# The network's small loads in the attention part, and the first shared tile among the last tiles of the normalisation

### Which function is being tuned?

```python
# x [1250, 768], 40000 edges
x = x + gnn(layernorm(x))     # two graph attention layers, then
                              # concat([x, out2]) @ Wu + bu
x = x + ffn(layernorm(x))
# ffn: router of 16 experts, top 4 of them (top 2 of 4 groups first):
logits = x @ router_w.T + router_b
scores = sigmoid(logits)
idx = top_k(where(group_mask, scores + corr_bias, 0), 4)
# every expert e, and the shared network twice as wide:
h = silu(x @ gWg[e] + gbg[e]) * (x @ gWu[e] + gbu[e])     # 768 -> 384
out_e = h @ gWd[e] + gbd[e]                               # 384 -> 768
shared = (silu(x @ sWg + sbg) * (x @ sWu + sbu)) @ sWd + sbd
```

### Which lines change?

The router weights, the small biases and the lower rows of Wu are loaded by the attention part; the last of these go into the tile of the down bias, which in the attention part also holds the two buffers `x0` and `out1_t[0]`. The down bias of the shared network is loaded behind all the shared weights. The rows of the first two tiles are read back at tiles 6 and 7 of the first loop. The turns and the gate product of tile 0, and the turns of tile 1, are placed among the last products of the normalisation; the router's PSUM bank moves from 2 to 3.

```diff
-        x0 = sb("x0", [P, D])
+        x0, spare = (keep["bd"][:, n * D:(n + 1) * D] for n in range(2))
...
-        out1_t = [sb(f"out1_t{b}", [P, KD, P]) for b in range(2)]
+        out1_t = [spare.rearrange("p (k n) -> p k n", k=KD), sb("out1_t1", [P, KD, P])[:, :, :]]
...
                 spread_shifts(one)
+                for n, rows in ((0, P), (1, N2 - P)):
+                    sp.dma_start(keep["b2_cols"][0:rows, n:n + 1],
+                                 a["b2"][n * P:n * P + rows].rearrange("(p o) -> p o", o=1)).then_inc(keep["b2_in"], 16)
+                sp.dma_start(keep["router"][:, :, :], a["router_w"].rearrange("(k p) e -> p k e", p=P))\
+                    .then_inc(keep["loaded"], 16)
+                sp.dma_start(keep["rb_row"][:, :], a["router_b"].partition_broadcast(P)).then_inc(keep["loaded"], 16)
+                sp.dma_start(keep["cb_row"][:, :], a["corr_bias"].partition_broadcast(P)).then_inc(keep["loaded"], 16)
                 spread_shifts(two)
+
+                sp.wait_ge(x0_turned, T)
+                sp.dma_start(x0, a["Wu"][D:D + P, :]).then_inc(keep["loaded"], 16)
+                sp.wait_ge(u_ready, 2 * T - 2)
+                sp.dma_start(spare[0:N2 - P, :], a["Wu"][D + P:D + N2, :]).then_inc(keep["loaded"], 16)
+                sp.dma_start(spare[N2 - P:N2 - P + 1, :], a["bu"].unsqueeze(0)).then_inc(keep["loaded"], 16)
...
-        wu_a, wu_b = x_row[0][:, :], x_row[1][0:REST + 1, :]
+        wu_a, wu_b = bd[:, 0:D], bd[0:REST + 1, D:2 * D]
...
-        ps_l, ps_b, ps_w = banks[:, 2, :], banks[:, 4:6, :], banks[:, 6:8, :]
+        ps_l, ps_b, ps_w = banks[:, 3, :], banks[:, 4:6, :], banks[:, 6:8, :]
...
-                sp.dma_start(wu_a, a["Wu"][D:D + P, :]).then_inc(loaded, 16)
-                sp.dma_start(wu_b[0:REST, :], a["Wu"][D + P:D + N2, :]).then_inc(loaded, 16)
-                sp.dma_start(wu_b[REST:REST + 1, :], a["bu"].unsqueeze(0)).then_inc(loaded, 16)
-                for n, rows in ((0, P), (1, REST)):
-                    sp.dma_start(b2_cols[0:rows, n:n + 1], a["b2"][n * P:n * P + rows].rearrange("(p o) -> p o", o=1))\
-                        .then_inc(b2_in, 16)
-                sp.dma_start(router[:, :, :], a["router_w"].rearrange("(k p) e -> p k e", p=P))\
-                    .then_inc(loaded, 16)
-                sp.dma_start(rb_row[:, :], a["router_b"].partition_broadcast(P)).then_inc(loaded, 16)
-                sp.dma_start(cb_row[:, :], a["corr_bias"].partition_broadcast(P)).then_inc(loaded, 16)
...
-                    if b == 0:
-                        down_bias(b, a["sbd"])
                     pieces(range(PIECES), b * PIECES, a["sWg"][:, cols], a["sWu"][:, cols], a["sWd"][cols, :])
+                sp.wait_ge(lower_ready, T)
+                down_bias(0, a["sbd"])
...
-                turn_out2(0)
-                for t in range(T + 2):
-                    if t + 1 < T:
-                        turn_out2(t + 1)
-                    if t < T:
-                        lower(t)
-                    if 1 <= t <= T:
-                        turn_xh(t - 1)
-                    if t >= 2:
-                        route(t - 2)
...
-                        pe.wait_ge(xh_t_out, T)
-                        pe.wait_ge(logits_out, T)
+                        pe.wait_ge(o_turned_out, T - 1)
...
-                for r in range(2):
-                    turn(r, r, 0, 16)
-                    turn(r, r, 1)
+                turn_out2(0)
+                for t in range(T - 1):
+                    turn_out2(t + 1)
+                    lower(t)
+                    if t >= 1:
+                        turn_xh(t - 1)
+                    if t >= 2:
+                        route(t - 2)
+                lower(T - 1)
+                turn(0, 0, 0, 16)
+                turn_xh(T - 2)
+                route(T - 3)
+                turn(0, 0, 1)
                 pe.wait_ge(piece_cut, KD)
                 pe.wait_ge(x_lo_ready, 2)
                 widen(0, 0, 0, ps_g[0], gate_ready)
+                turn_xh(T - 1)
+                turn(1, 1, 0, 16)
+                route(T - 2)
+                turn(1, 1, 1)
+                route(T - 1)
+                pe.wait_ge(xh_t_out, T)
                 widen(0, 0, 1, ps_u[0], up_ready)
+                pe.wait_ge(logits_out, T)
...
                 for t in range(T + 2):
                     b = t % 2
+                    if t == T:
+                        round_rows(0, 0, 0)
                     if t < T:
...
+                    if T - 4 <= t < T - 2:
+                        act.wait_ge(xh_stored[b], 16)
+                        load_rows(b, xh_dram, b)
+                    if t == T:
+                        round_rows(0, 0, 1)
+                        load_rows(0, xh_dram, 2)
+                round_rows(1, 1, 0)
+                round_rows(1, 1, 1)
+                load_rows(1, xh_dram, 3)
                 act.wait_ge(logits_out, T)
                 act.wait_ge(x1_stored, 16 * T)
                 nc.scalar.activation(scores[:, :, :], logits[:, :, :], ACT.Exp, scale=-1.0).then_inc(exp_ready, 1)
...
-                for b in range(2):
-                    load_rows(b, xh_dram, b)
                 load_base(0, x1_dram, 0, 0)
-                for b in range(2):
-                    round_rows(b, b, 0)
-                    round_rows(b, b, 1)
-                    load_rows(b, xh_dram, 2 + b)
                 silu(0)
...
+                    if t == T:
+                        rest_of_rows(0, 0, 0)
+                        rest_of_rows(0, 0, 1)
+                    if t == T + 1:
+                        rest_of_rows(1, 1, 0)
+                        rest_of_rows(1, 1, 1)
...
+                        if isinstance(v, int) and v == 0:
+                            dve.wait_ge(bd_in[0], 16)
...
-                dve.wait_ge(exp_ready, 1)
-                for r in range(2):
-                    rest_of_rows(r, r, 0)
-                    rest_of_rows(r, r, 1)
                 dve.wait_ge(piece_cut, KD)
                 bias_gate(0, 0, 0)
                 inside(0, 0, 0)
...
+            held(tokens, "bd", [P, 2 * D])
+            held(tokens, "router", [P, KD, EXPERTS])
+            held(tokens, "rb_row", [P, EXPERTS])
+            held(tokens, "cb_row", [P, EXPERTS])
+            held(tokens, "b2_cols", [P, 2])
+            for name in ("loaded", "b2_in"):
+                keep[name] = tokens.enter_context(nc.semaphore(name))
```

More of the change, by code:

```diff
@@ L724, in normalise @@
                         act.wait_ge(x0_turned, t)
-                    nc.scalar.activation(x0[:, :], acc[:, t, :], ACT.Identity, bias=x_shift[:, t:t + 1],
+                    nc.scalar.activation(x0, acc[:, t, :], ACT.Identity, bias=x_shift[:, t:t + 1],
                                          scale=x_rstd[:, t, 0:1]).then_inc(x0_ready, 1)
@@ L1122, in network @@
         acc, h2, ident, ones, eps = keep["acc"], keep["h2"], keep["ident"], keep["ones"], keep["eps"]
+        bd = keep["bd"]
         place_i, mix, tile_expert, ends_i = (keep[n] for n in ("place_i", "mix", "tile_expert", "ends_i"))
@@ L1135, in network @@
         bu = sb("bu", [P, 2 * I])
-        bd = sb("bd", [P, 2 * D])
         x_row = [sb(f"x_row{b}", [P, D]) for b in range(2)]
@@ L1151, in network @@
                 widened[:, :, :].rearrange("p w n -> p (w n)").rearrange("p (k n) -> p k n", k=KD)]
[L1152 to L1156, removed]
+        router, b2_cols, rb_row, cb_row = (keep[n] for n in ("router", "b2_cols", "rb_row", "cb_row"))
         logits = sb("logits", [P, T, EXPERTS])
@@ L1231, in network @@
         ps_plan = banks[:, 0, 0:2 * TE]
-        loaded = sem("loaded_c")
-        b2_in = sem("b2_in")
+        loaded, b2_in = keep["loaded"], keep["b2_in"]
         masks_made = sem("masks_made")
@@ L1437, in cut_pieces @@
                         else:
-                            if not isinstance(turns, int) or turns != 1:
+                            if not isinstance(turns, int) or turns >= SHARED:
                                 pool.wait_ge(bd_in[b], 16 * (biases - b))
@@ L1697, in _, with load_rows, round_rows @@
                     act.nop().then_inc(y_stored[b], 16 * AHEAD)
+                def load_rows(b, dram, at):
+                    act.dma_start(x_row[b][:, :], dram[ds(at * P, P), :]).then_inc(x_in[b], 16)
+                def round_rows(r, b, part):
+                    act.wait_ge(turned, AHEAD + 2 * r + part + 1)
+                    nc.scalar.copy(x_hi[b][:, 3 * part:3 * part + 3, :], ps_x[:, 0:I]).then_inc(x_hi_ready, 1)
                 for t in range(T + 2):
                     b = t % 2
+                    if t == T:
+                        round_rows(0, 0, 0)
                     if t < T:
@@ L1729, in _ @@
                 act.wait_ge(xh_stored[1], 16 * (T // 2))
[L1731 to L1736, removed]
                 def round_inner(v):
@@ L1827, in norm, with rest_of_rows @@
                                             ALU.mult).then_inc(xh_ready, 1)
```

(9 more changed lines are left out.)

### Where does the old version spend its time?

One profiled execution on the slowest core, in us unless ns is written; L12 is line 12 of the kernel. 1 busy time (PEld: TensorE's weight loads), 2 busy tenths in 40 slices (PEclk: granted clock), 3 DMA queues, 4 the chain that ended last, 5 costly groups with the idle time before them and its releaser, 6 DMA issues. The chain is left out here.

```text
span 1549.8 us, 24052 instructions
## 1 busy us (share of the span) xinstructions
PE 1278.5 (82%) x7020; PEld 1131.2 (73%) x7021; DVE 897.6 (58%) x1690; ACT 508.5 (33%) x1008; POOL 582.2 (38%) x483
## 2 busy tenths in 40 slices
PE   5877768879997597977788997589799999999970
PEld 3433335569997485767778997589799999999970
DVE  5888888778867683726565343133344444444445
ACT  5777851167763383321111111011111111111110
POOL 4000000000000001830005645898897871556885
PEclk9999989989999798979899999689899999999995
DMA  5577100201000102861227957666676662554558
GB/s 192 224 296 296 62 21 0 69 5 63 2 1 1 69 1 79 299 211 71 82 92 278 401 198 272 186 219 218 199 233 214 224 223 84 179 193 162 172 177 301
DMA packets 100774, 242.86 MB, mean 157 GB/s; under 512 B 11681, under 2 KB 45355, under 8 KB 99948
## 3 DMA queue, kind: packets, MB, share of 16 engines
q1 hardware_dynamic: 67532, 137.53, 26.6%
q10 hardware_dynamic: 26784, 73.15, 13.1%
q0 software_dynamic: 6400, 31.46, 5.9%
HBM read 156.32 MB, written 85.78 MB: 156 GB/s over the span
## 5 line engine op out<-in xcount | busy, mean ns | idle before, releaser
L1445 POOL TENSOR_TENSOR w_lo<-raw,w_hi 128x768 fp32r<-128x768 f32 x162 | 298.7, 1844 | 180.8 <-PE banks L1603 95.5
L1603 PE MATMUL banks<-w_hi,x_hi 128*128 (+1 forms) x828 | 299.2, 361 | 47.5 <-POOL w_lo L1445 41.0
L1736 ACT CAST x_hi<-banks 128x384 fp32r<-128x384 f32 x140 | 67.3, 481 | 687.9 <-PE banks L1590 211.3
L1603 PE MATMUL banks<-w_lo,x_hi 128*128 (+1 forms) x828 | 286.2, 346 | 0.0
L1603 PE MATMUL banks<-w_hi,x_lo 128*128 (+1 forms) x828 | 286.0, 345 | 0.0
L850 PE MATMUL banks_a<-h,weights 128*128 128x194 f32 (+1 forms) x1200 | 185.1, 315 | 27.4 <-DVE weights L994 26.8
L850 PEld LDWEIGHTS banks_a<-h,weights 128*128 128x128 f32 x1200 | 182.6, 195 | 33.5 <-DVE weights L994 28.8
L1603 PEld LDWEIGHTS banks<-w_hi,x_hi 128*128 128x128 f32 x828 | 163.4, 197 | 49.1 <-issue 49.1
L1603 PEld LDWEIGHTS banks<-w_lo,x_hi 128*128 128x128 f32 x828 | 163.3, 197 | 0.0
L1603 PEld LDWEIGHTS banks<-w_hi,x_lo 128*128 128x128 f32 x828 | 162.4, 196 | 0.0
L1429 POOL TENSOR_SCALAR w_hi<-raw 128x768 fp32r<-128x768 f32 x162 | 143.3, 884 | 10.1 <-DMA raw<-in_sWu 10.1
(11 more groups left out here) (238 smaller groups left out, 2089.8 us busy)
## 6 DMA issues: line engine op xcount, KB each, us to landing
list_dram<-h SPq DMA_DIRECT2D x5, 4608.0 KB, 13.8
x_row<-list_dram ACTq DMA_DIRECT2D x52, 384.0 KB, 3.5
raw<-in_gWg SPq DMA_DIRECT2D x96, 192.0 KB, 2.8
raw<-in_gWu SPq DMA_DIRECT2D x96, 192.0 KB, 3.3
raw<-in_gWd SPq DMA_DIRECT2D x48, 384.0 KB, 3.1
y_dram<-y ACTq DMA_DIRECT2D x48, 384.0 KB, 3.1
y_dram<-h SPq DMA_DIRECT2D x5, 1536.0 KB, 17.2
shift_rows<-shift_dram SPq DMA_DIRECT2D x6, 1280.0 KB, 5.9
```

The costliest lines, as they stand in the source:

```text
L1445: nc.gpsimd.tensor_tensor(w_lo[:, b, q * D:(q + 1) * D], r, hi.bitcast(F32), ALU.subtract).then_inc(piece_cut, 1)
L1603: last = nc.tensor.matmul(ps[:, 0:I], rows[b][:, k, :], piece(buffer, w, k, which * I, I), start=(k == 0 and m == 0), stop=(k == KD - 1 an ...
L1736: nc.scalar.copy(x_hi[b][:, 3 * part:3 * part + 3, :], ps_x[:, 0:I]).then_inc(x_hi_ready, 1)
```

### How long did it take before?

| | |
|---|---|
| median of three runs | 1549.3 us |
| profiled execution | 1551.53 us, span 1549.8 us, mean granted clock 0.931 |
| TensorE busy | 1278.5 us (82%) |
| VectorE, ScalarE, GpSimd busy | 897.6, 508.5, 582.2 us |
| start of the network part | about 604 us into the span |
| 620 to 640 us | TensorE busy 19.98 of 20, clock 1.00, DMA engines busy 0.87 |
| 655 to 665 us | TensorE busy 6.84 of 10, clock 0.83, DMA 0.93 |
| 665 to 675 us | TensorE busy 4.54 of 10, clock 0.50, DMA 0.75 |
| 675 to 685 us | TensorE busy 7.59 of 10, clock 0.65, DMA 0.86 |
| 685 to 695 us | TensorE busy 10.00 of 10, clock 1.00, DMA 0.23 |
| rounding of half a row tile (L1736) | mean 481 ns |

### What happened to the run time?

Faster: a run takes 0.77% less time than it did.

The kernel after takes 1538.83 us, the median of nine runs (1531.81 to 1545.28), against 1549.32 us before (1546.23 to 1557.79). The ratio is 0.9923, with a 95% interval of 0.9895 to 0.9950: 7.7 to 16.3 us less. The profiled execution after took 1531.81 us and is the fastest of the nine, so its span (1530.1 us, 19.7 us under that of the profile before) overstates the gain.

A forecast was written before the change was run, and what follows sets the result against it. TensorE was taken to set the pace around the change, standing still at the stage's start and after the last tile. Savings of 5.7 us (start) and 8.7 us (tail), together 14.4 us, gave 1535 us, range 1529 to 1541.

The forecast's parts named there:

- The tail in steps: From the last lower product to the first shared tile's gate products: 22.8 us, less 7.8 and 6.3, net 8.7 us saved.
- the gate products would wait for VectorE: End of normalisation: VectorE takes the last tile's norm first (5.1 us), so gate products start 7.8 us after the last lower product.
- The work behind them: Behind tile 0's gate products: three turns of 0.9 us, two routings of 1.41 and a 0.7 wait, given as 6.3 us.
- The step that failed: the start: Network stage start: with small loads done in the attention part, first transpose near 604.7 instead of 610.40, 5.7 us off the path.
- a little more if the clock held: Start and tail together: slightly more than the 14.4 us gain if the clock holds; no size given.
- all behind the first passes hangs on them: After the first steps: everything behind hangs on them, the list or GpSimd's cuts, so it should move up as a block.
- the feared way to a slower kernel: Gate products ahead of the last routings make exponential and plan the limit; list 2 us or more later, about 1553 us; slower 0.03.

### Why the prediction came out as it did

The prediction was 14.3 us off 1549.3 (1535, range 1529 to 1541). Measured were 1538.8 us, a ratio of 0.9923 (0.9895 to 0.9950), so 7.7 to 16.3 us less.

**Main cause.** The gain is made at the end of the normalisation. (A turn is a transpose on TensorE; the lower product multiplies a tile with the lower rows of Wu.) The first shared tile's rows are already in place, and its turns and gate products, and the turns of the second tile, run inside what used to be one chain: last norm, its turn, two routings, read of the rows, four turns. From the start of the last lower product to the turn of the first pass it took 33.0 us before and 22.7 us after. With this part of the change alone, the small loads left where they were, the kernel took 1540.9 us, a ratio of 0.9950 (0.9931 to 0.9968). Of the 10 us between those two profiles, the early read of the rows is worth 3.0 us (29.7 us against 32.7 with the old order of the work and the early loads), the new order 7.0 (22.7 against 29.7).

**The tail in steps.** Forecast were 8.7 us, measured 10.3. That the gate products would wait for VectorE, which takes the last norm first, was right; but they started 5.9 us after the last lower product and not 7.8, since the last step of that norm took 0.68 us where it had taken 2.15 in the profile before, and a turn 0.55 where 0.9 was forecast. The work behind them took 4.8 us (662.90 to 667.69) and not 6.3 (the forecast's own parts add up to 6.2), mostly because its turns ran at full clock, 0.49 and 0.55 us each, where the forecast had used 0.90 from rows at half clock. The 18 gate products themselves took 5.9 us at half clock and not 4.3 as before; the forecast had left that out.

The 1.5 us at the norm are mostly chance. In all eight profiles this step ended 0.4 to 0.5 us behind GpSimd's cut of a weight remainder (1.8 us) where that cut was under way or just starting as the step began, and it took up to 2.3 us accordingly, otherwise 0.7 to 1.1 us. For the last tile it took 0.9 to 2.15 us in the four profiles with the old order of the work and 0.7 to 1.9 us in the four with the new one. The stretch from the last lower product to the turn of the first pass took 31.2 to 33.0 us with the old order and the late read of the rows (three kernels) and 22.1 to 25.1 us with the new order (four kernels, one of them with filler in its waits). That is 8.9 us between the means, close to the 8.7 forecast.

**The step that failed: the start.** The forecast had 5.7 us off the path with the loads gone from in front of the first transpose. The wait did shrink, from 9.43 to 3.84 us. But the forecast let the tiles behind it move up unchanged. They start at half clock (1.2 GHz, a granted clock of 0.50), and the earlier start puts work where there had been waiting. In the profile after, first transpose to last lower product is 45.8 us instead of 43.7, so the start brought 3.4 us there and not 5.7. With the early loads alone TensorE ran at half clock for 16 us of work, that way was 48.7 us, and the time was 1548.2 us, a ratio of 0.9997 (0.9977 to 1.0016): no measurable gain from the start. With 20 filler transposes behind the last attention product, which leave the time from that product to the first transpose as it is, the clock stayed at 1.00, the way was 44.4 us, and the loads alone then gave 0.9962 (0.9942 to 0.9983). The whole change with the same filler took 1532.2 us (four runs), a ratio of 0.9874 (0.9835 to 0.9913). So it is the clock that took back the gain at the start: the profiles show it in this stretch, while the intervals of the times with and without the filler still overlap a little.

**How near the number came, and by what luck.** The medians are 10.5 us apart, 14.3 were forecast. In the two profiles the start gave 2.3 us less than forecast and the tail 1.6 us more, about as much as the 1.5 us of chance at the norm; the two partly cancel. The forecast also expected a little more if the clock held; at the start the clock worked the other way.

The Trainium skill, page "TensorE: Matmul & The Clock Gate", section "HAM oscillation — how this bites in real kernels", says that waits of TensorE let its clock fall again, so that the next burst starts slow. The traces agree at this place: half clock behind the 3.84 us wait, none where 2.35 us of it were filled. Another fall had no such wait in front of it: with the reordered tail alone the clock fell during the last lower product, though TensorE had stood still for only 0.30 us since 620 us.

**What moved as a block.** The forecast said that all behind the first passes hangs on them. That held: the list of expert rows is ready 76.4 us after the plan products in both profiles, and the rest takes 726.5 and 725.9 us. The exponential of the logits came at 668.4 us instead of 669.2, which is 1.6 us later counted from the end of the attention products, and the list was ready 16.7 us earlier by the same count; the feared way to a slower kernel, in which the exponential holds up the plan, did not occur.

**Why one profile would mislead.** The profiled executions are 19.7 us apart, more than the medians. Of that, 2.4 us arose before the network part, and 2.9 us in the passes up to the plan, which took 59.8 us at a mean clock of 0.94 and 56.9 us at 1.00 with the same work. The same passes took 63.7 us at 0.84 both with the tail alone and with the early loads and the early read of the rows. In the four profiles with the new order of the tail they took 56.9, 59.8, 60.1 and 63.7 us, so the difference is not the gain of that order; why the clock differed in them was not tested.

What stays open is why the half clock at the start lasted 16 us behind the first transpose in two kernels with the old order of the tail and under 6 us in two with the new one: TensorE's instructions there are the same, and each was profiled once. So how much of the start the change keeps, in the median, is not known; its median is 2.1 us under that of the tail alone, and their intervals overlap.

### What carries over to other kernels?

A wait taken away in front of TensorE was worth its length here only with TensorE's clock up when the work began: look at the granted clock of the wait and of the work behind it, and price that work at half clock where the engine stood still before. A serial chain at the end of a stage can be filled with the first steps of the next stage, with their data read early; price each step at the clock that it will have, not at that of the row it is read from. Compare stretches between fixed points and the times of many runs, since one profile can differ from the next by more than the change.

### What was not expected of the hardware?

- The end of the half clock at the start of the same stage moved from one execution to the next: TensorE's matmuls got faster near 605 us, 3.5 us behind the first transpose, in one kernel with the early start (the change with the waits of the tail filled) and at 619 us, 16.4 us behind it, in another (the early loads alone), with the same instructions on TensorE up to there. Whole executions differ in the clock too: the nine runs of the kernel after spread from 1531.81 us at a mean clock of 0.941 to 1545.28 us at 0.931. The Trainium skill, page "TensorE: Matmul & The Clock Gate", section "What's actually happening", says that the number of slow matmuls at the start of one and the same kernel varies from run to run; the traces fit that, but each kernel was profiled once, so none shows it.
- With twenty transposes of an identity matrix, 2.35 us in all, the clock stayed at 1.00 through a stretch of 3.85 us, of which the last 1.67 us were idle, and through the first tiles, in both kernels that had them. In the four profiles with the early start and without them it fell to 0.50 in the wait, at the latest as the first transpose began.
- In the tail the same kind of filler only delayed the fall: 1.00 from 655.2 to 658.6 us, but 0.74 from 661.5 to 668.0 us, although TensorE was busy for 6.47 of those 6.50 us, behind a wait of 0.73 us. With the tail alone the clock fell at 653.4 us, in the middle of a lower product, with a single gap of 0.30 us in the 33 us before.
- The last step of the norm on VectorE, the same instruction each time, took 0.68 to 2.3 us. Where GpSimd's cut of a weight remainder was under way or just starting as it began, it ended 0.4 to 0.5 us behind that cut (661.92 and 661.50 us in the kernel before).
